# The first norm of each batch on GpSimd instead of VectorE, in a cross-attention and expert kernel

## The diff under test

The first norm is taken out of VectorE's queue, where it stood between the third group of score maxima and the conversion of queries and keys, and is put at the head of GpSimd's turn, in front of the residual. In GpSimd's turn `keep_residual` now comes ahead of the inverse root of the first norm. VectorE's `stats_in` waits until the norm that last read the same statistics buffer is done.

```diff
@@ GpSimd @@
+            def norm_in(b, s):
+                ready, used = count(pool, b + 1), count(pool, b - 1)
+                pool.wait_ge(par0, 4)
+                pool.wait_ge(rstd1, ready)
+                wait(pool, t_done, used)
+                pool.tensor_scalar(xn[s % 2][:, :], xt[s % 4][:, :], mv1[s % 2][:, 0:1], rs1[s % 2][:, 0:1],
+                                   ALU.subtract, ALU.mult).then_inc(xn_done, 1)
+
             def body(b, s):
+                if live(b + 3):
+                    norm_in(b + 3, s + 3)
                 if live(b - 1):
                     residual(b - 1, s - 1)
+                if live(b + 3):
+                    keep_residual(b + 3, s + 3)
                 if live(b + 4):
                     inverse_root(b + 4, s + 4, stats1, mv1, rs1, eps1, rstd1)
-                if live(b + 3):
-                    keep_residual(b + 3, s + 3)
@@ VectorE @@
             def stats_in(b, s):
                 dve.wait_ge(x_ld[s % 4], 16 * rounds(b, s, 4))
+                wait(dve, xn_done, b - 1)
                 stats(xt[s % 4], b, s, st1, mv1, var1, stats1)
-
-            def norm_in(b, s):
-                dve.wait_ge(rstd1, b + 1)
-                wait(dve, t_done, b - 1)
-                dve.tensor_scalar(xn[s % 2][:, :], xt[s % 4][:, :], mv1[s % 2][:, 0:1], rs1[s % 2][:, 0:1],
-                                  ALU.subtract, ALU.mult).then_inc(xn_done, 1)
@@ VectorE, body @@
-                if live(b + 3):
-                    norm_in(b + 3, s + 3)
                 if live(b + 2) and at_least(b, -1):
                     queries_and_keys(b + 2, s + 2)
```

## The computation

```python
def layernorm(x, eps=1e-5):
    m = mean(x, -1); v = var(x, -1)
    return (x - m) / sqrt(v + eps)

# attention: queries from the normed x, keys and values from a context
q = layernorm(x) @ Wq + bq;  k = ctx @ Wk + bk;  v = ctx @ Wv + bv     # 16 heads of 16
x = x + softmax(q k^T / 4 + bias[rel]) v

# experts: each of 16 takes its 16 best tokens of each batch, besides a shared expert
h = layernorm(x)
x = x + scatter(gate * expert_e(h[top_e])) + shared(h)     # gelu(h Wg) * (h Wu), then Wd
```

## Baseline

| | before |
|---|---|
| median of three executions | 2801.9 us (2799.94 to 2803.78) |
| profiled execution's own time | 2801.15 us |
| its span in the trace | 2799.4 us |
| PE busy, whole span | 2710.5 us (97%) |
| DVE busy, whole span | 1876.1 us (67%) |
| ACT busy, whole span | 1536.8 us (55%) |
| POOL busy, whole span | 1234.4 us (44%) |
| 300 to 900 us: PE, DVE, ACT, POOL busy | 577.68, 556.33, 505.01, 287.92 of 600 us |

### One profiled run, no edit

How to read it: one execution, slowest core, us unless ns; L and a number is a source line. 1 busy time by engine, 2 the same in 40 slices (tenths; PEclk the granted TensorE clock), 3 DMA queues, 4 the chain that set the end, 5 groups by cost and what they waited for, 6 DMA issues and landing times.

```text
span 2799.4 us, 68288 instructions
## 1 busy us (share of the span) xinstructions
PE 2710.5 (97%) x22048; PEld 2324.2 (83%) x22048; DVE 1876.1 (67%) x6924; ACT 1536.8 (55%) x3846; POOL 1234.4 (44%) x1437
## 2 busy tenths in 40 slices
PE   7999999999999999999999999999999999999997
PEld 6777777777777777788888888888888888888886
DVE  7999999999999998576444445555555555555553
ACT  5888888888888888433333333333333333333332
POOL 3544444444444444000000015666666666666663
PEclk9999999999999999999999999999999999999999
DMA  3222222222222222332223324444444444444433
GB/s 104 75 81 79 79 77 81 80 79 77 80 79 81 77 78 82 128 102 100 90 90 98 104 90 84 84 83 84 83 84 83 83 84 82 84 83 83 84 62 39
DMA packets 222783, 235.08 MB, mean 84 GB/s; under 512 B 21952, under 2 KB 201536, under 8 KB 222528
## 3 DMA queue, kind: packets, MB, share of 16 engines
q1 hardware_dynamic: 172672, 165.61, 18.7%
q0 software_dynamic: 49152, 67.14, 14.6%
q10 hardware_dynamic: 832, 0.53, 0.1%
HBM read 130.44 MB, written 102.76 MB: 83 GB/s over the span
## 4 chain that ended last, share of the span: by engine, by line
PE 80%; DVE 13%; issue 6%; DVEq 0%; ACT 0%; POOL 0%; SPq 0%; DMA 0%; ACTq 0%; POOLq 0%
PE bank L931 38%; PE high L948 19%; PE high L387 7%; DVE sc L598 4%; PE bank L363 4%; PE low L406 3%; DVE qk L585 3%; PE low L340 2%; PE low L916 2%; PE low L329 1%; PE high L397 1%; DVE att L612 1%; DVE xn L573 1%; DVE st L560 1%; DVE nmax L598 1%
## 5 line engine op out<-in xcount | busy, mean ns | idle before, releaser
L510 ACT ACTIVATE pr<-sc,nmax 128x128 f32<-128x128 f32 x2048 | 650.8, 395 | 0.0
L931 PE MATMUL bank<-xhi,whi 128*128 128x512 f32 x1536 | 605.6, 394 | 3.0 <-DVE h L1161 3.0
L931 PE MATMUL bank<-xlo,whi 128*128 128x512 f32 x1536 | 599.9, 391 | 3.6 <-issue 3.6
L931 PE MATMUL bank<-xhi,wlo 128*128 128x512 f32 x1536 | 599.4, 390 | 0.0
L876 POOL DMA_INDIRECT out<-yo,idx x256 | 421.8, 1648 | 301.8 <-DVE yo L1186 217.4
L598 DVE CUSTOM_DVE_ANT_0 sc<-bank,nbias 128x128 f32<-128x128 f32 x2048 | 460.3, 285 | 19.7 <-issue 12.2
L857 POOL DMA_INDIRECT inp<-normed_rows,idx x256 | 277.4, 1084 | 443.0 <-DVE xlo L1147 329.6
L1017 ACT ACTIVATE g<-bank 128x512 f32<-128x512 f32 x384 | 228.7, 595 | 442.1 <-PE bank L931 442.1
L1168 DVE TENSOR_TENSOR hlo<-h,hhi 128x512 fp32r<-128x512 f32 x384 | 266.2, 693 | 271.8 <-ACT hhi L1023 271.8
L1023 ACT ACTIVATE hhi<-h 128x512 fp32r<-128x512 f32 x384 | 242.9, 632 | 357.6 <-DVE h L1161 357.6
L948 PE MATMUL high<-whi,hhi 128*128 128x256 f32 x1536 | 431.7, 281 | 2.8 <-DVE hlo L1168 2.8
(11 more groups left out here) (99 smaller groups left out, 3946.2 us busy)
## 6 DMA issues: line engine op xcount, KB each, us to landing
xt<-in_x SPq DMA_DIRECT2D x128, 128.0 KB, 2.0
ct<-in_ctx SPq DMA_DIRECT2D x128, 128.0 KB, 2.1
x_rows<-x SPq DMA_DIRECT2D x128, 128.0 KB, 1.7
normed_rows<-x SPq DMA_DIRECT2D x128, 128.0 KB, 1.7
normed_rows_transposed<-x2T SPq DMA_DIRECT2D x128, 128.0 KB, 1.7
inp<-normed_rows_transposed SPq DMA_DIRECT2D x32, 512.0 KB, 5.3
res<-x_rows SPq DMA_DIRECT2D x32, 512.0 KB, 4.7
out<-yo SPq DMA_DIRECT2D x32, 512.0 KB, 3.3
```

Source lines behind the costliest of these rows:

```text
L510: act.activation(pr[s % 2][:, g, j, :], sc[s % 2][:, g, j, :], ACT.Exp, bias=nmax[s % 2][:, g, j:j + 1], scale=-1.0).then_inc(exp_done[g], 1)
L931: last = pe.matmul(bank[:, :], w[k][ws][:, c * F + f * P:c * F + (f + 1) * P], x[s][:, c, :], start=m == 0, stop=m == len(parts) - 1)
```

## Timing with the edit

The kernel needs nearly the same time, 0.27% less.

The changed kernel takes 2793.53 us (median of seven executions, 2790.47 to 2795.47) against 2800.79 us before (also seven, 2798.71 to 2803.78; the 2801.9 us above is the median of three of them): the ratio is 0.9973, with a 95% interval of 0.9961 to 0.9985. It is faster by 7.3 us, a quarter of one per cent. The two profiled executions, from whose traces the rows come, differ by 6.6 us.

A forecast was written before the change was run, and what follows sets the result against it. In the attention stage TensorE and VectorE were taken to alternate at being last. One term, 128 x 0.09 = 12 us, off the 2801.9 us before gave 2790 us, with the expert stage unchanged; range 2774 to 2801 us.

The forecast's parts named there:

- 0.09 us a batch: Attention stage: assumed gain from removing the first norm from VectorE's queue, taken between 0.04 and 0.23 us; 128 x 0.09 = 12 us.
- The norm is on the chain for 0.23 us a batch: Attention stage, VectorE's first norm before the conversion: 2.7% of the chain of waits, at most 29 us in 128 batches.
- the bounds of 0.04 and 0.23: Gain per batch at the conversion: 0.04 us where it then waits for TensorE's products, 0.23 us the norm's whole chain share.
- the turn read: The batch shown in the profile before: products end at 607.94 us, conversion starts at 607.98 us, claimed gain 0.04 us.
- GpSimd has room: GpSimd's turn: a norm of 1.22 us fits, since it sits idle 3.45 us a batch before the residual, which isn't held up.
- The strongest way to the other side: New norm beside VectorE's score maxima and conversion: slowing each other 0.2 us a batch gives 2815 us; slower overall had 0.09.

## Afterwards

### Why the prediction was right in total and wrong in its sum

Forecast were 2790 us and a gain of 12 us at 0.09 us a batch; measured were 2793.5 us and 7.3 us. Direction and range held, but most of the gain didn't come from where the sum had it; that the total came near was in part luck.

**The main cause.** The norm left VectorE's queue and GpSimd's calls changed their order, and nearly all of the 6.95 us that the attention stage gained came in three places. First, 2.33 us at the start: batch 0's norm no longer stands behind constants that wait for weights until 11.77 us, so the mirroring of the bias behind it on TensorE starts at 10.39 us in place of 13.11. With this one norm called earlier on VectorE itself, and nothing else changed, the kernel before took 2.5 us less. Second, 1.82 us in the three turns in which VectorE also splits the shared weights and sets the turn; of this 1.03 us was there with those norms back on VectorE too, from the changed order of GpSimd's calls, which shortens a cast from 1.01 to 0.66 us. Third, 2.54 us in the 113 turns behind them, where one in four went from 8.48 to 8.40 us.

**"The norm is on the chain for 0.23 us a batch, and that is the most that its removal can give there": the bound held, and it was far off.** The steady turns gained 2.54 us in 113 turns, 0.022 us each. Two paths lead to the conversion of queries and keys: VectorE's queue with the norm, and TensorE's products. They ended almost together. After the change the conversion starts 0.03 or 0.04 us after the products' end in each of 69 turns read; before, it did so in 52 of 69, where the norm held nothing up. Only in the other 17, every fourth turn, did it start 0.11 or 0.12 us after them: VectorE was late by 0.08 us, and that is what came back. The rest of the norm's time turned into a wait: the conversion now waits 0.23 us a batch for TensorE.

**"0.09 us a batch, between the bounds of 0.04 and 0.23": this is the step that failed.** At 0.022 us a turn the term is 2.9 us for 128 batches, not 12. Even the lower bound was too high. The prediction took the 0.04 us from the products' end at 607.94 us, which is modelled, to the conversion's start at 607.98 us for a gain; but a conversion that waits for TensorE starts just that much later (610.56 and 610.60 us after the change). So the turn read had nothing to give, and it is 8.44 us long before and after. The next turn of the same trace had 0.12 us in that place, 0.08 us too much; in one turn of four that is 0.02 us a turn, or 2.6 us in 128, near what was measured.

Behind the products lies a loop: TensorE's products, then VectorE's conversion, reciprocal and normalised output, then TensorE again, whose wait for that output stayed at 11.2 us in 600 (11.5 before). Two runs show that a loop through the conversion sets three turns in four. With 0.4 us taken out of the conversion (one of its three instructions left out) the turn fell from 8.40 to 8.01 us and the kernel to 2757.9 us; with VectorE's busy time cut by 0.36 us a turn elsewhere (the aggregation of the statistics left out; (539.57 - 513.94) / 71), it stayed at 8.40 us. That the loop closes through the reciprocal and the output is read from the waits; no run shortened these two. Here, what was taken from VectorE ahead of the loop turned into a wait, but for the 0.08 us in one turn of four; what was taken from the conversion inside it was gained in full.

**What the sum lacked.** It multiplied one turn by 128, and left out the start and the three turns with the weights, which gave 4.15 of the 6.95 us that the attention stage gained. The total was near because the one term was too large by 9 us and two were missing.

**"GpSimd has room": right.** Its norm takes 1.22 us, it still waits 172.8 us in 70 batches for the attention output, and the residual comes no later. **"The strongest way to the other side", GpSimd and VectorE slowing each other by 0.2 us a batch: it didn't happen.** A score maximum took 286 ns against 285 before, and the conversion's instructions 483 and 474 ns against 482 and 475. Nor does the new norm run beside the conversion from 300 to 900 us: it ends 0.31 to 0.66 us before that starts. Where the two engines do block each other, at the cast, the new order of the calls took a collision away.

### What to carry to other kernels

When the profile puts an instruction on the chain, look for the other wait of the instruction behind it. Compare the gap between that other wait's end and the instruction's start with the gap of an instruction that is known to wait there (here 0.04 us): in the steady turns here, what was above it came back, and no more. If both waits end within a few hundredths of a microsecond, moving the first one away only renames the wait, and the gain has to come from inside the loop that is left (here, the conversion: 0.39 us a turn for 0.4 us taken out). And a change in a pipelined loop acts three times: in the steady turn, in the filling of the pipeline, where a queue's order can put early work behind a late load, and in the odd turns that carry extra work. Read each of them from its own rows.

### What the runs showed of the hardware

VectorE's cast of 128x1024 elements between two SBUF tiles took 0.66 us when no GpSimd instruction was under way at its start and 1.01 us when it started 0.28 us into a 0.73 us GpSimd addition. Beside that cast and the 1.23 us subtraction behind it, GpSimd's one-column instructions took 0.64 and 1.54 us in place of 0.19 and 0.55 us. The score maxima, which read one operand from PSUM, showed none of it beside GpSimd's 1.22 us norms (0.28 to 0.29 us each in the turn shown). The Trainium skill says on the page "SBUF — State Buffer", in "Who interferes with whom", that a cast in a two-port mode and a GpSimd instruction exclude each other for a whole instruction, and that the one that comes second waits. The trace agrees: the delay of 0.35 us is near the 0.45 us that the addition still had to run, though no row shows in which mode the cast ran.

On GpSimd the norm, with one full operand and two factors of one column, took 1.22 us, longer than an addition of two full operands of that size, 0.73 us, and three times VectorE's 0.41 us.
